# Last three sequences of a 16-sequence attention and FFN layer: second norm, y turns, FFN and gates by pairs of tiles, and the last three steps written out as one order

### What does this kernel compute?

```
x: (16, 512) tokens                      # 16 sequences of 512 tokens, D = 256, 16 heads of 16
h = table.T[x] + bias
u = layernorm(h)
q, k = l2norm per head of u@Wq, u@Wk;  v = u@Wv;  beta = sigmoid(u@Wb + bb)
s = tril(q @ k.T * beta over key tokens)           # no softmax
h = h + (s @ v) @ Wo
y = layernorm(h)
base = y @ base_W.T + base_b;  shared = (y @ shared_A.T) @ shared_B.T        # rank 16
gate = softmax(y @ router_W.T + router_b); top 2 of 6 kept and renormalized
routed = sum_e gate_e * (y @ routed_A[e].T) @ routed_B[e].T                  # rank 16
out = h + base + shared + routed
```

### What was edited?

The three last steps are replaced by one function `drain` for each engine, in which a is sequence 15, b is 14 and c is 13. From sequence 13's FFN on, everything of stage c, and the second norm and y turns of 14 and 15, goes by pairs of tiles. The two front banks become one tensor, and the FFN of a pair lies in them, except two pairs that use score banks: the second of 14 and the first of 15. The scores of 15 no longer wait for residual 2 of 14. Sequence 15 keeps its residual in its `rows` buffer. GpSimd's half of the last second norm goes to ScalarE, and 36 dummy transposes remain in the drain.

```diff
-    for s in range(SEQS - 2, SEQS + 1):
-        step(0, s)
+    drain(Seq(0, SEQS - 1), Seq(0, SEQS - 2), Seq(0, SEQS - 3))
...
-        front = [ps(f"front{i}", [P, L]) for i in range(2)]
+        fronts = ps("fronts", [P, 2, L])
+        front = [fronts[:, i, :] for i in range(2)]
...
+        def pair_banks(c, p):
+            if is_last(c) and p == 0:
+                return ffn[:, 2:4, :]
+            if c.number == SEQS - 2 and p == 1:
+                return ffn[:, 0:2, :]
+            return fronts[:]
+        def h2_of(c):
+            return rows[0] if is_last(c) else h2[c.parity]
+        def gates_of(c, p):
+            if p is None:
+                return slice(0, T), T, ranked, gating, partial(c.at, GATE_STEPS), elog_ready, c.at(1, 1)
+            return (pair_tiles(p), PAIR, pair_banks(c, p)[:, :, D:FF], pair_gating,
+                    lambda k: GATE_STEPS * pair_of(c, p) + k, pair_elog_ready, pair_of(c, p) + 1)
...
# VectorE: every gate instruction takes the tiles of its pair
-                    nc.vector.tensor_reduce(lmax[:], logit[:], AX.X, ALU.max).then_inc(gating, 1)
+                    nc.vector.tensor_reduce(lmax[:, ts], logit[:, ts], AX.X, ALU.max).then_inc(steps_of, 1)
...
+                def pair_y_low(c, p):
+                    dve.wait_ge(pair_y_high_ready, pair_of(c, p) - 1)
+                    tokens_ = slice(PAIR * P * p, PAIR * P * (p + 1))
+                    nc.vector.tensor_tensor(yT_low[:, :, tokens_], cps[:].rearrange("p (k l) -> p k l", k=KH),
+                                            yT_high[:, :, tokens_], ALU.subtract).then_inc(pair_y_low_ready, 1)
...
# VectorE, drain, from the last masks of sequence 15 on
+                    mask(a, 2)
+                    residual2(c, 2)
+                    residual2(c, 3)
+                    residual1(a, 1)
+                    mask(a, 3)
+                    attn_out(a, 2)
+                    pair_var(a, 0)
+                    gate_a(b, 0)
+                    residual1(a, 2)
+                    gate_rank(b, 0)
+                    gate_b(b, 0)
+                    pair_shift(a, 0)
+                    gate_c(b, 0)
+                    attn_out(a, 3)
+                    gate_a(b, 1)
+                    gate_rank(b, 1)
+                    residual1(a, 3)
+                    pair_y_low(a, 0)
+                    pair_var(a, 1)
+                    gate_b(b, 1)
+                    pair_shift(a, 1)
+                    gate_c(b, 1)
+                    residual2(b, 0)
+                    residual2(b, 1)
+                    gate_a(a, 0)
+                    gate_rank(a, 0)
+                    pair_y_low(a, 1)
+                    residual2(b, 2)
+                    residual2(b, 3)
+                    gate_b(a, 0)
+                    gate_c(a, 0)
+                    gate_a(a, 1)
+                    gate_rank(a, 1)
+                    gate_b(a, 1)
+                    gate_c(a, 1)
+                    residual2(a, 0)
...
# TensorE
-                        wait_for(pe, out_ready, b.at(T, -T))
+                        if not is_last(b):
+                            wait_for(pe, out_ready, b.at(T, -T))
...
+                def pair_ff(c, t):
+                    bank = pair_banks(c, t // PAIR)[:, t % PAIR, 0:FF]
+                    if c.number == FIRST_PAIRED:
+                        pe.wait_ge(y_low_ready, c.at(KH, KH))
+                    else:
+                        pe.wait_ge(pair_y_low_ready, pair_of(c, t // PAIR) - 1)
+                    if is_last(c) and t < PAIR:
+                        pe.wait_ge(masked, c.at(T * GROUPS, GROUPS * T - 1 + t))
...
+                    for k in range(KH):
+                        for i, (y, w_part) in enumerate(((yT_high, 0), (yT_high, 1), (yT_low, 0))):
+                            mm = nc.tensor.matmul(bank, y[:, k, t * P:t * P + P], wff[w_part][:, k, :],
+                                                  start=(k == 0 and i == 0), stop=(k == KH - 1 and i == 2))
+                    mm.then_inc(ff_ready, 1)
...
# TensorE, drain, from projection 2 of sequence 14 on
+                    b_project(b, 2)
+                    a_v(a, 3)
+                    pair_ff(c, 0)
+                    pair_ff(c, 1)
+                    b_heads(b, 3)
+                    pair_y(b, 0)
+                    b_scores(a, 0)
+                    b_project(b, 3)
+                    pair_turn(c, 0)
+                    pair_low(c, 0)
+                    b_kv(a)
+                    b_scores(a, 1)
+                    pair_ff(c, 2)
+                    b_heads(a, 0)
+                    pair_ff(c, 3)
+                    b_project(a, 0)
+                    pair_y(b, 1)
+                    b_scores(a, 2)
+                    b_heads(a, 1)
+                    pair_turn(c, 1)
+                    b_project(a, 1)
+                    pair_low(c, 1)
+                    b_scores(a, 3)
+                    pair_ff(b, 0)
+                    b_heads(a, 2)
+                    pair_ff(b, 1)
+                    b_project(a, 2)
+                    pair_ff(b, 2)
+                    b_heads(a, 3)
+                    pair_ff(b, 3)
+                    pair_turn(b, 0)
+                    b_project(a, 3)
+                    pair_y(a, 0)
+                    pair_low(b, 0)
+                    pe.wait_ge(masked, a.at(T * GROUPS, T * GROUPS))
+                    keep_busy(ffn[:, 3], 6)
+                    pair_ff(a, 0)
+                    pair_ff(a, 1)
+                    pair_turn(b, 1)
+                    pe.wait_ge(h2_ready, a.at(T, T))
+                    keep_busy(attn, 5)
+                    pair_y(a, 1)
+                    pair_low(b, 1)
+                    keep_busy(attn, 6)
+                    pair_ff(a, 2)
+                    pair_ff(a, 3)
+                    pair_turn(a, 0)
+                    keep_busy(attn, 9)
+                    pair_low(a, 0)
+                    keep_busy(attn, 5)
+                    pair_turn(a, 1)
+                    keep_busy(attn, 5)
+                    pair_low(a, 1)
```

More of the change, by code:

```diff
@@ L1 @@
+from functools import partial
 import numpy as np
@@ L45 @@
 GATE_STEPS = 12
+PAIR = 2
+FIRST_PAIRED = SEQS - 3
 KNORM_STEPS = 3
@@ L78, in is_third, with is_last, pair_of, pair_tiles @@
     return isinstance(seq.number, int) and seq.number == 2
+def is_last(seq):
+    return isinstance(seq.number, int) and seq.number == SEQS - 1
+def pair_of(seq, p):
+    return (seq.number - FIRST_PAIRED) * (T // PAIR) + p
+def pair_tiles(p):
+    return slice(PAIR * p, PAIR * p + PAIR)
 def wait_for(engine, semaphore, value):
@@ L96, in v_heads, with steps @@
     return x[:, :, 0:3:2, :]
-def steps(engine, run):
+def steps(engine, run, drain):
     def step(j, s, loop=False):
@@ L340, in run, with store, drain @@
                     if c:
[L342 to L351, removed]
+                        sp.wait_ge(out_ready, c.at(T, T))
+                        sp.dma_start(out_t[c.number], h2[c.parity][:]).then_inc(stored, 16)
+                def store(c, first, last):
+                    sp.wait_ge(out_ready, c.at(T, last))
+                    sp.dma_start(out_t[c.number][:, first:last, :], h2_of(c)[:, first:last, :]).then_inc(stored, 16)
+                def drain(a, b, c):
+                    store(c, 0, 2)
+                    store(c, 2, 4)
+                    store(b, 0, 2)
+                    store(b, 2, 4)
+                    store(a, 0, 2)
+                    store(a, 2, 3)
+                    store(a, 3, 4)
+                steps(sp, run, drain)
+                sp.wait_ge(stored, 16 * (FIRST_PAIRED + 7))
             @block.gpsimd
@@ L447, in run, with drain @@
                         scale_v(a)
[L449 to L456, removed]
+                def drain(a, b, c):
+                    square_low(a, 0)
+                    square_low(a, 1)
+                    halve_q(a, 0)
+                    halve_q(a, 1)
+                    scale_v(a, 0)
+                    scale_v(a, 1)
+                    scale_v(a, 2)
+                    scale_v(a, 3)
+                steps(pool, run, drain)
             @block.scalar
@@ new lines, in pair_norm @@
+                def pair_norm(b, p):
+                    act.wait_ge(pair_nmr_ready, pair_of(b, p) - 1)
+                    if is_last(b):
+                        act.wait_ge(pair_y_turned, p + 1)
+                    else:
+                        act.wait_ge(cps_ready, b.at(3, -1))
+                    for t in range(PAIR * p, PAIR * p + PAIR):
+                        nc.scalar.activation(yn[:, t, :], h2_of(b)[:, t, :], ACT.Identity,
+                                             bias=nmr2[:, t:t + 1], scale=rstd2[:, t:t + 1]) \
+                            .then_inc(pair_yn_ready, 1)
@@ L636, in run, with drain @@
                     if b:
-                        norm_2(a, b)
-                steps(act, run)
+                        norm_2(b)
+                def drain(a, b, c):
+                    square_high(a, 0)
```

(200 more changed lines are left out.)

126 lines of the change are left out of this document (80 added, 46 removed).

### What does the profiler show before the change?

One profiled execution on the slowest core, in us unless ns is written; L12 is line 12 of the kernel. 1 busy time (PEld: TensorE's weight loads), 2 busy tenths in 40 slices (PEclk: granted clock), 3 DMA queues, 4 the chain that ended last, 5 costly groups with the idle time before them and its releaser, 6 DMA issues.

```text
span 613.4 us, 16676 instructions
## 1 busy us (share of the span) xinstructions
PE 571.4 (93%) x5983; PEld 462.3 (75%) x5983; DVE 490.9 (80%) x1214; ACT 313.9 (51%) x753; POOL 256.4 (42%) x340
## 2 busy tenths in 40 slices
PE   4779899999999999999999999999999999996777
PEld 4557678787878878787878878787877878784566
DVE  3448698897979798897979798897979798776653
ACT  2674745546555555546555655646564654622020
POOL 5746544537171535527072544527073452310000
PEclk9999999999999999999999999999999999997899
DMA  4100101102020200102020100102020100101011
GB/s 143 56 19 20 35 2 29 42 2 71 2 69 0 68 0 22 47 0 68 0 68 0 59 10 17 51 0 68 0 68 0 35 34 0 36 1 35 2 35 35
DMA packets 14511, 19.17 MB, mean 31 GB/s; under 512 B 2338, under 2 KB 12435, under 8 KB 14483
## 3 DMA queue, kind: packets, MB, share of 16 engines
q1 hardware_dynamic: 11410, 10.40, 5.1%
q0 software_dynamic: 3072, 8.39, 4.7%
HBM read 10.39 MB, written 8.39 MB: 31 GB/s over the span
## 4 chain that ended last, share of the span: by engine, by line
PE 80%; DVE 13%; ACT 3%; issue 3%; DMA 1%; DVEq 0%; POOL 0%; ACTq 0%; POOLq 0%
PE score L1023 11%; PE front L977 11%; PE attn L1066 10%; PE score L1127 10%; PE attn L1079 9%; PE front L990 8%; DVE probs L657 7%; PE score L1136 5%; PE attn L1060 5%; PE attn L1037 2%; PE front L962 2%; PE front L1010 1%; PE cps L1113 1%; DVE state L675 1%; PE cps L1101 1%
## 5 line engine op out<-in xcount | busy, mean ns | idle before, releaser
L657 DVE TENSOR_TENSOR probs<-score,causal 128x512 f32<-128x512 f32 x256 | 159.0, 684 | 31.4 <-PE score L1023 29.7
L423 POOL TENSOR_TENSOR vz<-vraw,vscale 128x256 f32<-128x256 f32 x64 | 44.9, 730 | 106.3 <-DVE vscale L784 106.3
L1023 PE MATMUL score<-qeo,kT 32*128 32x256 f32 x1024 | 74.3, 405 | 0.0
L1066 PE MATMUL attn<-probs,vz 128*32 128x128 f32 x2048 | 69.4, 276 | 5.0 <-DVE state L675 4.6
L368 POOL DMA_INDIRECT rows<-table_in,idx x64 | 62.3, 973 | 27.8 <-issue 14.6
L1079 PE MATMUL attn<-wo,attnT 128*128 128x256 f32 x256 | 70.0, 396 | 2.3 <-DVE attnT L668 2.3
L403 POOL TENSOR_SCALAR xn<-rows,rstd,nmr 128x256 f32<-128x256 f32 x30 | 16.3, 550 | 128.0 <-DVE nmr L808 128.0
L1066 PEld LDWEIGHTS attn<-probs,vz 128*32 128x32 f32 x2048 | 52.5, 110 | 16.6 <-issue 16.6
L1079 PEld LDWEIGHTS attn<-wo,attnT 128*128 128x128 f32 x256 | 44.8, 191 | 19.2 <-issue 12.0
L1023 PEld LDWEIGHTS score<-qeo,kT 32*128 32x128 f32 x1024 | 46.8, 186 | 12.3 <-issue 9.7
L393 POOL TENSOR_TENSOR qsq_low<-rq,qsq_high 128x512 fp32r<-128x512 f32 x32 | 40.5, 1286 | 28.2 <-ACT qsq_high L506 28.1
(11 more groups left out here) (114 smaller groups left out, 1315.4 us busy)
## 6 DMA issues: line engine op xcount, KB each, us to landing
result<-h SPq DMA_DIRECT2D x15, 512.0 KB, 2.9
rows<-table_in,idx POOLq DMA_INDIRECT x64, 2.9
result<-h SPq DMA_DIRECT2D x4, 128.0 KB, 1.8
wff_raw<-w_ff_in SPq DMA_DIRECT2D x1, 374.0 KB
vraw<-w_vb_in SPq DMA_DIRECT2D x1, 272.0 KB, 4.2
ksq<-w_q_in SPq DMA_DIRECT2D x1, 256.0 KB, 3.7
ksq<-w_k_in SPq DMA_DIRECT2D x1, 256.0 KB, 3.9
wo<-w_o_in SPq DMA_DIRECT2D x1, 256.0 KB
```

The source lines that it names most:

```text
L423: nc.gpsimd.tensor_tensor(v_heads(vz[a.parity], t, 0, PAIRS), v3, s3, ALU.mult) \
L657: nc.vector.tensor_tensor(probs[t % 2][:, g].rearrange("p m e l -> p (m e) l"), score[:, g].rearrange("p m e l -> p (m e) l"), causal[:].u ...
L1023: mm = nc.tensor.matmul(score[:, g, m].rearrange("p e l -> p (e l)"), kT[b.parity][rows_, m, t * P:t * P + P], qeo[b.parity][rows_, m, t]. ...
L1066: mm = nc.tensor.matmul(oT[GP * g:GP * g + GP, m, :], vz[b.parity][:, t, 4 * m + g, DH * odd:DH * odd + 2 * DH], probs[t % 2][:, g, m, odd ...
```

### How long did it take before?

| | us |
|---|---|
| median of 3 runs | 615.77 (615.35 to 615.95) |
| profiled execution | 615.71 |
| its span, first to last instruction | 613.4 |
| TensorE matmul busy | 571.4 (93%) |
| VectorE busy | 490.9 (80%) |
| ScalarE busy | 313.9 (51%) |
| GpSimd busy | 256.4 (42%) |
| mean granted TensorE clock | 0.992 of full |

### Faster or slower?

Faster: a run takes 3.1% less time than it did.

The changed kernel takes 598.43 us (median of 597.20, 598.18, 598.68 and 601.08) against 615.86 us before (615.35, 615.77, 615.95 and 626.41, where the last counts as a slow execution and is left out of the ratio). The ratio is put at 0.9689, 95% interval 0.9632 to 0.9746; the two medians as they stand give 0.972, inside that interval. The profiled execution took 601.08 us and its span is 598.8 us.

A forecast was written before the change was run, and what follows sets the result against it. Order and dependence bound the last three steps before; VectorE's sum, about 63.5 us, becomes the drain's bound. The hand walk ends near 597.5 us, 2 us go back for hand-overs; predicted 601.5 us, 8 in 10 between 597 and 607.5.

The forecast's parts named there:

- Which wait it was: Drain: sequence 15's scores stop waiting for residual 2 of 13's and 14's tiles, so FFNs of 13 and 14 fill attention gaps.
- first mask of 15: Drain, walked: mask 0 of sequence 15 ends near 555 us, 9 us earlier.
- its last attention output: Drain, walked: sequence 15's last attention output comes near 579 us, 8.5 us earlier.
- the rest to the end: Behind 15's last attention output: 19 us instead of 25.8, since half of 15's FFN is done by then.
- The end that it named: End of the hand walk: near 597.5 us with the last store, 16 us less, before hand-overs.
- the price of halved gates: VectorE, drain: some twelve more gate instructions per sequence, three sequences, about 0.17 us fixed each; adds about 6.5 us, sum 63.5.
- the walk: Last three steps: the new order stepped through with these durations, ending near 597.5 us.
- 2 us given back for hand-overs between engines: Added to the walk's end because a walk forgets hand-overs between engines: 2 us.
- The way to the other side: Drain: one late ScalarE or VectorE item holds both engines, TensorE's clock falls, no overlap: about 619 us; slower given 0.04.

### Why the forecast had the direction and the mechanism, and came out too small

**Main cause.** The change took 18.9 us off the last three steps, which here run from the state matmuls of sequence 14 to the end (89.5 to 70.6 us), since FFN, gates and residual 2 of sequences 13 and 14 now run under the attention of sequence 15, whose scores no longer wait for residual 2 of 13. With everything of the change kept in pairs but put in the order of before, those steps took 90.6 us: no gain at all. With only the scores of 15 held until sequence 13 was done, they took 85.4 us. So among pairs, and undone one after the other, releasing these scores is worth 14.8 us and moving the work of 14 under them 5.2; of the 14.8, about 3.0 is clock, since with dummy transposes in the waits (clock 1.00) the held kernel took 82.4 us.

**Which wait it was.** The section on the change names residual 2 of sequence 14, and the forecast those of 13 and 14. It is that of 13 alone. In the kernel before, the four residuals of 13 ended at 560.2 us and the first scores of 15 began at 560.8, while those of 14 began only at 592.4:

```profile
559.76 0.42 DVE L700 TENSOR_TENSOR h<-score,h 128x256 f32<-128x256 f32 x1 [0.43 <-PE score L1136]
592.44 1.72 DVE L700 TENSOR_TENSOR h<-score,h 128x256 f32<-128x256 f32 x4 [0.15 <-PE score L1136]
```

**The pairs are what allows the order.** The front banks hold two tiles, so only a pair's FFN fits in them. In the order of before the pairs cost about what they give (90.6 against 89.5 us): the last attention output of 15 came 3.5 us later than before, and the rest took 2.4 us less. In the new order they have a gain of their own in the tail: with the gates of sequence 15 in one piece the last three steps took 73.3 us, 2.7 more. Of these, 0.8 us is that the gates behind the last FFN then handle four tiles instead of two, and 0.85 that four residuals follow them instead of two. The half of the last second norm that went from GpSimd to ScalarE, and the residual kept in `rows`, weren't undone alone; both are in the kernel with the order of before, which gained nothing.

**Where the work goes, as forecast.** The forecast had the first mask of 15 end about 9 us earlier, its last attention output 8.5 us earlier, and the rest to the end take 19 instead of 25.8 us. Counted from the start of the last three steps the first mask came 10.0 us earlier, the last attention output 12.1, and the rest took 18.9. The tail held; at the last attention output the forecast was 3.6 us late, 1.0 of it already at the first mask. The end that it named, 597.5 us, makes 73.5 us of the last three steps, 2.9 more than measured; its own parts, 579.1 and 19, add up to 598.1, 0.6 us later.

**First missed step: the price of halved gates.** It took 0.17 us of fixed time for each of twelve more instructions in three sequences, 6.5 us more VectorE work and a sum of 63.5 (36 times 0.17 is 6.1, and 56.7 and 6.5 are 63.2). VectorE was busy 59.8 us, 3.1 more than the 56.7 of before. The reported durations grew almost as forecast: there are 44 more instructions, 42 of them in the gates, and the durations add up to 6.2 us more (62.0 before, 68.3 after). But consecutive instructions overlap, which is the sum of durations less the busy time: 5.3 us before and 8.5 after. The last sequence's masks show it: four at 681 ns each take 2.48 us in the chain, not 2.72, as each starts about 0.08 us ahead of the end of the one before. In the gates it is so where two instructions don't depend on each other; where one waits for the other, the full time is paid:

```profile
551.41 0.17 DVE L860 TENSOR_REDUCE lmax<-logit 128x2 f32<-128x12 f32 x1
551.61 0.17 DVE L862 TENSOR_TENSOR lsub<-logit,lmax 128x12 f32<-128x12 f32 x1
551.70 0.37 DVE L865 TENSOR_TENSOR above<-logit 128x72 f32<-128x72 f32 x2
```

`lsub` needs `lmax` and starts 0.03 us behind its end; `above` doesn't need `lsub` and starts 0.08 us ahead of its end. The Trainium skill (Perfetto Trace Analysis, Optimizing Scalar/DVE Operations) says that each such instruction has a data-access overhead, and that the profiled latency is about twice that overhead, because the write acknowledgement overlaps with the next instruction; the masks here agree in kind, with 0.08 us of overlap. The trace of the kernel before had the same 2.48 us rows, so this could have been read ahead of time. It also bears on the walk: from the end of the first mask of 15 to its last attention output the forecast had 23.7 us and the run 21.2, and VectorE's reported durations there add up to 3.1 us more than the time in which it was busy (22.5 against 19.4). That this is why the walk was late is an inference; its single steps are not on record.

**Second missed step: 2 us given back for hand-overs between engines.** The forecast added them to a walk that, at 73.5 us, was 2.9 too long without them. Hand-overs did cost time: VectorE idled 4.8 of the 51.7 us up to the last attention output and 6.0 of the 18.9 behind it. How much of this the walk had already is not shown. The 2.9 us of the walk and these 2 us are 4.9 us of the last three steps. In device time the forecast was 601.5 us, 14.3 less than the 615.77 before, and the median is 598.43, 17.3 less; the ratio 0.9689 would be 19.2 us of 615.77.

**The way to the other side didn't occur.** It was that the rigid order holds both engines and TensorE falls to the lower clock, and it was priced at 619 us, though 6.5 us of extra gates on 615.8 would be 622.3. VectorE idled 4.8 us up to the last attention output and TensorE's clock was 1.00. The kernel in pairs with the order of before took 618.87 us. The clock was not the gain either: dummy transposes that brought the kernel before to 1.00 throughout its last three steps left them at 88.5 us. They cost about 2.7 us themselves, so the clock is worth an estimated 3.7 us there, and 5.1 at most (36.6 us at a mean clock of 0.86), of 18.9. And the 36 dummies of the changed kernel do nothing measurable: without them the steps took 70.7 us.

**The low clock is a follower of the wait.** In the kernel that held the scores of 15, the 24 us behind the attention of 14 had VectorE busy for 12.0 us and TensorE for 17.2, at a granted clock of 0.64, a mean of 1.2 and 2.4 GHz. The Trainium skill (TensorE: Matmul & The Clock Gate, What's actually happening) has the array at 1.2 GHz after idle and at 2.4 GHz after busy stretches; the traces agree, with 0.64 in the held kernel against 1.00 up to the last attention output of the changed one.

### What carries over to other kernels?

When a software pipeline drains, look for the buffer that forces the last item's first stage to wait for the item ahead, and move that item's output elsewhere, in pieces small enough to fit; splitting without reordering gave nothing here. When halving instructions, price them by how far apart their starts lie in a row of independent ones, and by reported duration only where each waits for the one before. Compare the stretch that changed, not whole spans, when another stretch varies by microseconds.

### What did the runs show of the hardware that I had not expected?

The stretch ahead of the change varied from one execution to the next. The state matmuls of sequence 14 began at 523.87 us in the profile of the kernel before, but at 529.01 us in that of the same kernel with dummies added only near the end, and between 527.0 and 528.7 us in the others. Four us of the start-up in three profiles, the kernel before, that with dummies, and the changed one:

```profile
28.00:32.00 4.00, 3.62 (x27) 3.40 (x28) 2.03 (x4) 2.09 (x6) 3.08 (x6) 1.00 0.02 4
```

```profile
28.00:32.00 4.00, 3.76 (x17) 3.67 (x18) 2.34 (x5) 1.77 (x4) 3.97 (x7) 0.57 0.00 0
```

```profile
28.00:32.00 4.00, 3.50 (x15) 2.83 (x15) 3.21 (x5) 1.58 (x4) 4.00 (x7) 0.68 0.00 0
```

In the start-up TensorE waits often, and in two of the three its granted clock fell, to 0.57 and 0.68. The changed kernel's own executions fit: 597.20 us at a mean granted clock of 1.000, 601.08 at 0.994. It is not the change, as the kernel with dummies shows it too.

But more than half of the delay is something else. Two VectorE additions of 128x128 (`state`) take 0.67 us together where nothing holds them. In the profile of the kernel before they took 0.67 us at 45.6 us and 2.38 at 75.9. In each of the seven other profiles one of these two groups took 2.7 us more. At the first one, in the kernel before and in the changed one:

```profile
45.57 0.67 DVE L680 TENSOR_TENSOR state<-state 128x128 f32<-128x128 f32 x2
46.87 2.52 POOL L393 TENSOR_TENSOR qsq_low<-rq,qsq_high 128x512 fp32r<-128x512 f32 x2
```

```profile
48.69 3.37 DVE L822 TENSOR_TENSOR state<-state 128x128 f32<-128x128 f32 x2
48.60 2.51 POOL L450 TENSOR_TENSOR qsq_low<-rq,qsq_high 128x512 fp32r<-128x512 f32 x2
```

Before, VectorE was through when GpSimd (POOL) began its products; in the changed kernel the products began 0.1 us ahead of the additions, which ended only behind them. In the kernel with dummies it was the second group, and in the window around its end TensorE worked only 0.8 of 4 us:

```profile
77.25 5.06 DVE L680 TENSOR_TENSOR state<-state 128x128 f32<-128x128 f32 x2
80.00:84.00 4.00, 0.81 (x3) 0.62 (x3) 3.96 (x6) 1.14 (x4) 4.00 (x7) 0.89 0.00 0
```

That the work of GpSimd holds VectorE up is what these rows suggest; no run here changed it alone. What decides from one execution to the next which group is held, and where the clock falls, stays open.
